# Probabilities as the stationary operand, DMA transposes, single local scores, and layer-norm sums beside the matmuls in a transformer kernel on eight cores

**Profiler page.** One profiled execution on the slowest core, in us unless ns is written; L12 is line 12 of the kernel. 1 busy time (PEld: TensorE's weight loads), 2 busy tenths in 40 slices (PEclk: granted clock), 3 DMA queues, 4 the chain that ended last, 5 costly groups with the idle time before them and its releaser, 6 DMA issues.

```text
span 4322.2 us, 37290 instructions; the slowest of 8 cores (4311.1 to 4322.2 us)
## 1 busy us (share of the span) xinstructions
PE 3116.3 (72%) x11488; PEld 1080.0 (25%) x11488; DVE 1455.0 (34%) x3019; ACT 1031.0 (24%) x1433; POOL 333.3 (8%) x433
## 2 busy tenths in 40 slices
PE   4766676676626667888689699566788885985896
PEld 2312121121102222222134144222222221431342
DVE  2322322112124444444531421244444445224313
ACT  0042425435402222233111110112233321111111
POOL 0000000000003210000010010123000000200110
PEclk9957677777757765555699799777555556986897
DMA  4200000000040010000153041200100010522332
GB/s 123 39 0 0 0 0 1 0 0 1 0 126 20 1 25 1 1 1 1 27 84 49 0 69 25 49 20 1 25 1 1 1 27 13 99 52 49 54 54 63
DMA packets 52812, 119.16 MB, mean 28 GB/s; under 512 B 5884, under 2 KB 6140, under 8 KB 50576
## 3 DMA queue, kind: packets, MB, share of 16 engines
q0 software_dynamic: 43120, 82.93, 11.7%
q1 hardware_dynamic: 9504, 33.85, 2.4%
HBM read 174.07 MB, written 16.78 MB: 44 GB/s over the span
## 4 chain that ended last, share of the span: by engine, by line
PE 63%; DVE 13%; ACT 11%; issue 9%; DMA 3%; DVEq 1%; POOL 0%; ACTq 0%; another core or an unknown queue 0%; POOLq 0%
PE PS L1003 7%; PE PS L1005 7%; PE PS L1017 7%; PE PS L802 5%; PE PS L591 4%; PE PS L785 4%; ACT AR L412 3%; PE PS L748 3%; PE PS L789 3%; PE PS L356 3%; PE PS L468 2%; PE PS L381 2%; ACT AR L218 2%; DMA AR<-fqkv 2%; PE PS L903 2%
## 5 line engine op out<-in xcount | busy, mean ns | idle before, releaser
L1003 PE MATMUL PS<-AR 128*128 128x512 bf16 (+1 forms) x1408 | 544.3, 387 | 46.6 <-DVE AR L986 46.6
L1005 PE MATMUL PS<-AR 128*128 128x512 bf16 (+1 forms) x1408 | 543.6, 386 | 0.0
L845 ACT ACTIVATE AR<-PS 128x512 bf16<-128x512 f32 x448 | 243.3, 594 | 676.5 <-PE PS L789 676.5
L412 ACT ACTIVATE AR<-PS 128x1024 bf16<-128x1024 f32 x320 | 310.1, 1021 | 324.6 <-PE PS L356 203.7
L1017 PE MATMUL PS<-AR 128*128 128x512 bf16 (+1 forms) x1408 | 323.1, 384 | 11.0 <-DVE AR L1047 7.6
L356 PE MATMUL PS<-AR 64*128 64x512 bf16 x640 | 200.9, 493 | 137.0 <-ACT AR L412 87.3
L1047 DVE SCALAR_TENSOR_TENSOR AR<-PS,FBIA,AR 128x512 bf16<-128x512 f32 (+1 forms) x176 | 132.0, 750 | 480.1 <-ACT AR L1032 480.1
L218 ACT ACTIVATE AR<-AR 128x512 bf16<-128x512 bf16 x128 | 80.6, 629 | 706.8 <-DVE AR L951 269.4
L591 PE MATMUL PS<-AR 128*128 128x512 bf16 x512 | 169.9, 501 | 109.8 <-DMA AR<-fqkv 92.0
L802 PE MATMUL PS<-AR 128*65 128x512 bf16 x448 | 239.0, 631 | 11.2 <-DVE AR L873 11.2
L1032 ACT ACTIVATE AR<-PS,FBIA 128x512 bf16<-128x512 f32 (+1 forms) x176 | 120.9, 687 | 528.1 <-PE PS L1005 528.0
(11 more groups left out here) (125 smaller groups left out, 3282.7 us busy)
## 6 DMA issues: line engine op xcount, KB each, us to landing
AR<-fw1p POOLq DMA_DIRECT2D x176, 256.0 KB, 4.5
AR<-fw POOLq DMA_DIRECT2D x42, 256.0 KB, 6.5
XT<-xt SPq DMA_DIRECT2D x8, 1024.0 KB, 31.0
xin_spill<-XT SPq DMA_DIRECT2D x8, 1024.0 KB, 21.7
AR<-rot SPq DMA_DIRECT2D x16, 512.0 KB, 7.6
XT<-xin_spill POOLq DMA_DIRECT2D x32, 256.0 KB, 4.3
out_xt<-XT SPq DMA_DIRECT2D x32, 256.0 KB, 2.4
AR<-fqkv POOLq DMA_DIRECT2D x16, 384.0 KB, 21.7
```

Of the source, the lines that this page charges most:

```text
L412: act.activation(out=e.ptA(side * 2 + p % 2), in_=bank(e, 2 * side, 0, 1024), func=AF.Exp).then_inc(*g.done("p_exp", tc, hp, p, side))
L845: act.activation(out=e.ptF(tj % 2)[:, side * 512:(side + 1) * 512], in_=bank(e, 2 + side), func=AF.Exp).then_inc(*g.done("fp_exp", l, w, h ...
L1003: pe.matmul(out=bank(e, ch, 0, 512, 0, hcs), lhsT=e.w1(c % 3, 0)[:, dc * 128:dc * 128 + hcs], rhs=e.h2n(dc)[:, ch * 512:(ch + 1) * 512], s ...
L1005: i = pe.matmul(out=bank(e, 2 + ch, 0, 512, 0, hcs), lhsT=e.w1(c % 3, 1)[:, dc * 128:dc * 128 + hcs], rhs=e.h2n(dc)[:, ch * 512:(ch + 1) * ...
```

**Starting point.**

| what | us |
|---|---|
| median of three runs | 4323.24 (4322.16 to 4343.24) |
| profiled execution | 4323.8, its span on the slowest core 4322.2 |
| spans of the eight cores | 4311.1 to 4322.2, granted TensorE clock 0.725 to 0.731 |
| TensorE busy (PE) | 3116.3 (72%) |
| VectorE busy (DVE) | 1455.0 (34%) |
| ScalarE busy (ACT) | 1031.0 (24%) |
| GpSimd busy (POOL) | 333.3 (8%) |
| score matmuls of the first attention (L356), first to last start | 211.2 to 1146.2 |
| projection matmuls L591, first start in layer 0 and in layer 1 | 1278.1, 2752.9 |
| window matmuls with v (L802), first to last start, layer 0 | 1561.9 to 2060.4 |
| the same, layer 1 | 3039.6 to 3537.5 |
| first MLP matmuls (L1003), first start, layer 0 and layer 1 | 2161.8, 3637.5 |
| last second-MLP matmul (L1017), start | 4284.5 |

**Reference program.**

```python
# per batch element b: x is [2048, 1024]
# 1. causal attention, 16 heads of 64, over all 2048 tokens
q, k, v = split_heads(x @ Wq.T * dh ** -0.5, x @ Wkv.T)
e = exp(where(causal_mask, mask_value, q @ k.T) - max)
x = layernorm(x + (e @ v / (sum(e) + 1e-8)) @ Wo.T)
x0 = x
# 2. two layers l
for l in range(2):
    h = shift_token(x)                 # the upper half of the features is taken from the token before
    q, k, v = split_heads(h @ wqkv[l])       # 8 heads of 64
    q, k = rotary_xpos(l2norm(q) * q_scale, l2norm(k) * k_scale)
    # windows of 512 tokens; a query sees itself and the 512 keys before it
    attn = softmax(where((i < j) | (i > j + 512) | (j == -1), mask_value, 8 * q @ k.T))
    x = x + (attn @ v) @ wo[l]
    h = layernorm(shift_token(x)) * ln_g[l] + ln_b[l]
    a, g = split(h @ w1[l] + b1[l])          # 2 x 2730
    x = x + (a * gelu(g)) @ w2[l] + b2[l]
out = layernorm(x0 + x)
```

**Patch.** Nearly every function is rewritten; the mathematics stays the same.

- Start: k, v and the first queries go through eight PSUM banks in rotation, emptied by ScalarE and VectorE in turn; x is loaded as bf16 by casting DMAs.
- First attention: exponentials are taken for both heads of a pair in one instruction, blocks above the diagonal are left out, and the product with v has a 128x128 block of probabilities as the stationary operand and 65 columns of v as the moving one. The output has queries on partitions and is normalized there, then turned by four DMA transposes a chunk. Query projection of the next chunk, output projection of the last one and the layer-norm sums are handed out between the score matmuls.
- Projection: q and k columns are reordered so that the rotation is taken between two blocks without a permutation matmul; 128 plain DMAs a layer then move 32-row strips to their places.
- Windowed attention: 64 units a layer (128 queries by a head pair). Scores have queries on partitions and up to 640 keys, and are computed once, with masks added by matmul; the maximum is one reduction of both heads, the exponential also sums, one DMA transpose per unit turns the probabilities, and the product with v follows four units later. Output projection and layer-norm sums of earlier chunks are put between units.
- MLP: the layer-norm sums, squares and outputs of later chunks, and the final layer norm, are put between MLP matmuls; the last block of 42 hidden rows of both halves is one product; w1 has four buffers in place of three.

In the attention over the whole sequence:

```diff
-def pe_pv(pe, e, tc, hp, p, side):
...
-    for u in range(2):
-        tj = 2 * p + u
-        i = pe.matmul(out=bank(e, 4 + side, 0, 512, 0, 65), lhsT=e.vA(tj, 2 * hp + side),
-                      rhs=e.ptA(side * 2 + p % 2)[:, u * 512:(u + 1) * 512],
-                      start=(tj == 0), stop=(tj == 4 * tc + 3))
...
+def pe_scores(pe, e, tc, n, hp, j):
...
+    c0 = max(0, j - 4 * tc) * 128
+    if n > 1:
+        pe.wait_ge(*g.on("p_exp", n - 2))
...
+    for side in range(2):
+        i = pe.matmul(out=bank(e, 2 * (n % 2) + side, c0, 512),
+                      lhsT=kT(e, hp, j * 128, 128, side * 64, side * 64 + 64),
+                      rhs=qA(e, tc, hp, c0, 512 - c0, side * 64, side * 64 + 64), start=True, stop=True)
+    i.then_inc(*g.done("s_mm", n))
+def pe_pv(pe, e, tc, n, hp, j):
...
+    r = max(0, j - 4 * tc)
+    pe.wait_ge(*g.on("p_exp", n))
+    if j >= 4 * tc:
+        pe.wait_ge(*g.on("p_tri", n))
...
+    for side in range(2):
+        for qt in range(r, 4):
+            i = pe.matmul(out=bank(e, 4 + side, qt * 65, qt * 65 + 65), lhsT=pA(e, n, side, qt * 128, 128),
+                          rhs=vA(e, j, 2 * hp + side), start=(j == 0 and qt == 0), stop=(j == 4 * tc + qt),
+                          skip_group_check=True)
+    i.then_inc(*g.done("pv_mm", n))
+def pe_attn_a(pe, e, tc):
+    nj = 4 * tc + 4
+    for n, hp, j in steps(tc):
+        pe_scores(pe, e, tc, n, hp, j)
+        if j == 2:
+            fill = pe_fill_a(pe, e, tc, hp)
+            left = 4 * len(groups(tc, hp))
+            for _ in range(min(left, 4)):
+                next(fill, None)
+            left = max(left - 4, 0)
+        if len(e.late) == 2:
+            pe_pv(pe, e, *e.late.pop(0))
+        e.late.append((tc, n, hp, j))
+        if j > 2:
+            for _ in range(-(-left // (nj - j))):
+                next(fill, None)
+                left -= 1
+        if j == nj - 1:
+            for _ in fill:
+                pass
+    if tc == NCH - 1:
+        for item in e.late:
+            pe_pv(pe, e, *item)
+def act_attn_a(act, e, tc):
...
+    for k, (n, hp, j) in enumerate(steps(tc)):
+        c0 = max(0, j - 4 * tc) * 128
+        act.wait_ge(*g.on("s_mm", n))
+        if n > 2:
+            act.wait_ge(*g.on("pv_mm", n - 3))
+        act.activation(out=pA2(e, n, c0, 512), in_=pair(e, 2 * (n % 2), c0, 512), func=AF.Exp).then_inc(
+            *g.done("p_exp", n))
...
+def sp_oT(sp, e, tc):
+    g = e.g
+    sp.wait_ge(*g.on("o_out", tc, 7))
+    sp.wait_ge(*(g.on("wo_mm", tc - 1, 7) if tc > 0 else g.on("q_mm", 1, 7)))
+    for qt in range(4):
+        sp.dma_start_transpose(out=bf(e, A_OT, 4096).rearrange("p (f c) -> p f c", f=8)[
+            :, :, qt * 128:(qt + 1) * 128], in_=bf(e, A_ON + qt * 2048, 1024)).then_inc(
+            *g.landed("oT_in", tc, qt))
```

In the projection of a layer:

```diff
+def pe_proj(pe, e, l):
+    g = e.g
+    pe.wait_ge(*g.on("fqkv", l))
+    for c in range(NCH):
+        pe.wait_ge(*g.on("h_cast", l, c))
+        if (l, c) == (0, 0):
+            pe_fv(pe, e, l, 0, 0)
+            pe_fv(pe, e, l, 0, 1)
+            pe_tail_a(pe, e)
+        for b in range(4):
+            pe_fqk(pe, e, l, c, b)
+            if b > 0:
+                pe_fss(pe, e, l, c, b - 1)
+            if (l, c, b) == (0, 0, 0):
+                pe_tail_a_end(pe, e)
+        if (l, c) != (0, 0):
+            pe_fv(pe, e, l, c, 0)
+        pe_fss(pe, e, l, c, 3)
+        if (l, c) != (0, 0):
+            pe_fv(pe, e, l, c, 1)
+def sp_move(sp, e, l, c, b):
+    g = e.g
+    n = 4 * c + b
+    sp.wait_ge(*g.on("qk_fin", l, c, b))
+    to = qF if b < 2 else kF
+    for k in range(2):
+        for j in range(4):
+            row = (j % 2) * 64 + k * 32
+            sp.dma_start(out=to(e, 2 * (b % 2) + j // 2, c * 512, 512, row, row + 32),
+                         in_=stage(e, n)[j * 32:(j + 1) * 32, k * 512:(k + 1) * 512]).then_inc(
+                *g.landed("moved%d" % (n % 2), *((l, n) if (k, j) == (1, 3) else (l, n, k, j))))
```

In the windowed attention:

```diff
-def pe_max(pe, e, l, w, hp):
...
-                masked = s1 == nj or (ti >= 4 and s0 == 0)
-                pe.matmul(out=e.ps[:, c0 + s0:c0 + s1],
-                          lhsT=e.qT(hp)[side * 64:side * 64 + 64, ti * 128:(ti + 1) * 128],
-                          rhs=e.kTf(hp)[side * 64:side * 64 + 64, tj0 * 128 + s0: tj0 * 128 + s1],
...
-def pe_win_scores(pe, e, l, w, hp, tj):
...
-            pe.wait_ge(*g.on("fp_exp", l, w, hp, tj - 1, side))
-        pe.matmul(out=bank(e, 2 + side), lhsT=e.kTf(hp)[side * 64:side * 64 + 64, tj * 128:(tj + 1) * 128],
-                  rhs=e.qT(hp)[side * 64:side * 64 + 64, w * 512: w * 512 + 512], start=True, stop=False)
-    for side in range(2):
-        for r in range(ka, kb + 1):
-            i = pe.matmul(out=bank(e, 2 + side, r * 128, (r + 1) * 128), lhsT=e.SEL4B[:, r * 128:(r + 1) * 128],
-                          rhs=e.negmr[side], start=False, stop=(r == kb))
...
-def pe_win_pv(pe, e, l, w, hp, tj):
...
-            pe.wait_ge(*g.on("fo_num", l, *((w, hp - 1) if hp > 0 else (w - 1, 3)), side))
-        pe.matmul(out=bank(e, 4 + side, 0, 512, 0, 65), lhsT=e.vF(tj, 2 * hp + side),
-                  rhs=e.ptF(tj % 2)[:, side * 512:(side + 1) * 512], start=(tj == tj0),
-                  stop=(tj == 4 * w + 3)).then_inc(*g.done("fpv_mm", l, w, hp, tj, side))
+def pe_unit(pe, e, l, n, ti, hp):
+    g = e.g
+    k = nkeys(ti)
+    t0 = max(ti - 4, 0) * 128
+    if n > 1:
+        pe.wait_ge(*g.on("fp_exp", l, n - 2, 1))
+    def mask(side, c0, what, start):
+        pe.matmul(out=scores_at(e, n, side, k, c0, c0 + 128), lhsT=e.IDENT, rhs=what, start=start,
+                  stop=False, skip_group_check=True)
+    def scores(side, c0, c1):
+        rows = (side * 64, side * 64 + 64)
+        return pe.matmul(out=scores_at(e, n, side, k, c0, c1), lhsT=qF(e, hp, ti * 128, 128, *rows),
+                         rhs=kF(e, hp, t0 + c0, c1 - c0, *rows), start=False, stop=True,
+                         skip_group_check=True)
+    if k == 640:
+        mask(0, 0, e.OLD, True)
+        mask(0, 512, e.NEW, True)
+        mask(1, 0, e.OLD, False)
+        mask(1, 512, e.NEW, True)
+        scores(0, 512, 640).then_inc(*g.done("sc_a", l, n))
+        scores(0, 0, 512)
+        scores(1, 128, 640)
+        pe.wait_ge(*g.on("sc_a", l, n))
+        scores(1, 0, 128).then_inc(*g.done("sc_mm", l, n))
+    else:
+        mask(0, k - 128, e.NEW, True)
+        mask(1, k - 128, e.NEW, True)
+        scores(0, 0, k)
+        scores(1, 0, k).then_inc(*g.done("sc_mm", l, n))
+def pe_unit_pv(pe, e, l, n, ti, hp):
+    g = e.g
+    nb = nkeys(ti) // 128
+    pe.wait_ge(*g.on("pt%d" % (n % 3), l, n))
...
+        h = 2 * hp + side
+        for b in range(nb):
+            i = pe.matmul(out=bank(e, 6, h * 64, h * 64 + 64),
+                          lhsT=ptbuf(e, n, 1280)[:, (side * nb + b) * 128:(side * nb + b + 1) * 128],
+                          rhs=vF(e, ti - nb + 1 + b, h, 64), start=(h == 0 and b == 0), stop=(b == nb - 1),
...
+    i.then_inc(*g.done("fpv_mm", l, n))
+def pe_attn_f(pe, e, l):
...
+    late = []
+    for n, ti, hp in UNITS:
+        c, k = n // 16, n % 16
+        pe_unit(pe, e, l, n, ti, hp)
+        if n >= LAG:
+            pe_unit_pv(pe, e, l, *late.pop(0))
+        late.append((n, ti, hp))
+        if c > 1 and k < 8:
+            if k == 0:
+                pe.wait_ge(*g.on(*freed))
+            pe_stat(pe, e, ("F", l, c - 2), k, *tail_bufs(e, k), 7)
+            freed = ("ln_var", "F", l, c - 2)
+        if c > 0:
+            for dc in FWO_AT.get(k, ()):
+                pe_fwo(pe, e, l, c - 1, dc, freed)
+                freed = ("fwo_x", l, c - 1, dc)
...
+def dve_unit(dve, e, l, n, ti, hp):
+    g = e.g
+    k = nkeys(ti)
+    dve.wait_ge(*g.on("sc_mm", l, n))
+    o = 1536 * (n % 2)
+    step = 896 if k == 640 else 1024
+    both = e.ps[:, o: o + 2 * step].rearrange("p (s c) -> p s c", s=2)[:, :, 0:k]
+    dve.tensor_reduce(out=nm2(e, n), in_=both, axis=AX.X, op=ALU.max, negate=True).then_inc(
+        *g.done("s_max", l, n))
+def act_attn_f(act, e, l):
...
+    for n, ti, hp in UNITS:
...
+        k = nkeys(ti)
+        if n > 2:
+            act.wait_ge(*g.on("pt%d" % (n % 3), l, n - 3))
+        act.wait_ge(*g.on("s_max", l, n))
...
+        for side in range(2):
+            act.activation(out=pbuf(e, n, side, k), in_=scores_at(e, n, side, k, 0, k), func=AF.Exp,
+                           bias=nm(e, n, side), accum_out=den(e, ti, 2 * hp + side, 1)).then_inc(
+                *g.done("fp_exp", l, n, side))
...
+def sp_attn_f(sp, e, l):
+    g = e.g
+    for n, ti, hp in UNITS:
+        k = nkeys(ti)
+        sp.wait_ge(*g.on("fp_exp", l, n, 1))
+        if n > 5:
+            sp.wait_ge(*g.on("fpv_mm", l, n - 6))
+        sp.dma_start_transpose(out=ptbuf(e, n, 2 * k).rearrange("p (b c) -> p b c", c=128),
+                               in_=pbuf(e, n, 0, 2 * k)).then_inc(*g.landed("pt%d" % (n % 3), l, n))
...
```

(116 more changed lines are left out.)

2003 lines of the change are left out of this document (1054 added, 949 removed).

**Effect.** The kernel now needs 44.9% less time.

The kernel after takes 2391.12 us (median of ten runs, 2388.25 to 2576.86); the ratio to the kernel before, run beside it on the same chip, is 0.5509, 95% interval 0.5488 to 0.5530. The profiled execution took 2390.51 us, its span on the slowest core 2388.9. Some executions of every kernel here were disturbed; the ratios leave them out.

What follows compares the result with a forecast made beforehand. TensorE was taken to bound the kernel, through stages that keep it waiting or slow: 160 + 500 + 2 x (130 + 260 + 505) + 20 = 2,470 us, plus some 70 for seams, gives 2,540 us, range 2,330 to 2,950.

Steps and rivals of the forecast that it cites:

- The first attention takes 500 us, and TensorE ends last, as the clock sinks: First attention: 500 us against about 1,070 before, TensorE ending last because thin use of the array sinks the clock below full.
- the upper price: First attention, product with v: a weight load's 128 ns for each of 2176 products, 279 us in all.
- Windows with output projection take 260 us a layer: Window stage with output projection: 260 us a layer against about 540 before.
- The loop of scores, maximum and exponentials: Windows, per unit with two sets of banks: about 2.1 us at full clock, 2.6 to 4 at half, unless transposes set the pace.
- The way to the other side: Windows: 128 transposes of 128x1280 take 17 us or more each in series, adding about 1,800 us; kernel near 4,350 us.
- MLP 505 us a layer, last norm 20 us: MLP: 2,080 matmuls are 464 us, with sums and output projection 505 a layer, against 640 to 690; last layer norm 20 us.
- The reason given, norms no longer between matmuls: MLP: 505 us a layer against 640 to 690, as the layer norms no longer stand between.
- 130 us for a projection: Projections: 384 matmuls 86 us, VectorE's 64 passes 48 us and as much again; 130 us a layer against about 285.
- Start 160 us, 70 us for seams: Start: 576 matmuls are 129 us, 160 with first loads; some 70 us for seams between stages that won't close.

**Why the prediction was right, and which of its terms was not.**

The forecast was 2,540 us with 2,330 to 2,950 as the range, by a sum over stages; the kernel took 2391.12 us, 0.5509 (0.5488 to 0.5530) of the kernel before. The direction and the range hold. The main cause of the outcome is that work between engines which ran in a row, at the seams of head pairs, chunks and MLP halves, is gone or lies beside other work, and with it went 365 of TensorE's 418 idle us in the first attention. That stage alone gave 708 of 1,933 us. With the old normalization chain, the strict order of head pairs, the projections in blocks, v stationary and the blocks above the diagonal all back, the kernel took 2778.46 us, and the time from the first to the last score matmul, which had gone from 935 to 379 us, rose again to 766. Of 556 us, 387 are so shown by a run.

- **The first attention takes 500 us, and TensorE ends last, as the clock sinks.** The size of this step failed: the stage took 382 us. The term that was mis-sized is the price of TensorE's work. The prediction priced a product of 65 columns between 28 and 128 ns, 61 to 279 us for all 2176, beside 121 us of scores and 100 us of projections; its 500 us are what these come to with the upper price. In the chain of waits below (kernel after, start and length; L521 product with v, L502 scores), eight products take 0.35 us at full clock and 0.55 at half, 44 and 69 ns each, so 96 to 150 us for all. It priced two score matmuls in a row; a pair takes 0.32 us at full clock and 0.54 at half, while one full matmul of 128 rows takes 0.214 us (280 in 60 us). It also counted 448 projection matmuls here; 384 stand in this stage, and the last 64 run in the next. The rest of the step is borne out in part: the clock was 0.89, below full, and of the chain of waits 61% are matmuls and 21% exponentials, so TensorE did end last for the most part. A key block without a projection is 0.67 us of TensorE at full clock and 1.09 at half, beside 1.03 us of exponentials; with four projection matmuls 0.86 us come on top. What the lower clock costs in this stage, no run separates.

```profile
277.45 0.32 PE PS L502 x2
277.77 0.35 PE PS L521 x8
...
506.45 0.54 PE PS L502 x2
506.99 0.55 PE PS L521 x8
```

- **What the form of the product is worth.** With v stationary and 512 columns moving, as before, the kernel took 2400.02 us, 9 us more. The probabilities as the stationary operand do not shorten the stage by more than these 10 us; what they allow is an output with queries on partitions, whose normalization is three short VectorE operations in place of a chain of over 5 us. Putting that old chain alone on top of the four other undone things cost 179 us for 32 head pairs. The prediction had no term for it.
- **Windows with output projection take 260 us a layer.** 244 and 257 us. The loop of scores, maximum and exponentials that it named is about half of the path: with the scores computed twice, both stages grew by 48 us. In the chain of waits of layer 0 masks and scores are 19%, the maximum 17%, the exponentials 11%; output projection, layer-norm output, squares and norm sums, put between the units, are another 19%, of which the loop as forecast had nothing. A unit took 3.8 us on average, inside the 2.6 to 4 us of the forecast. The stages run at a granted clock of 0.61 to 0.64, as forecast below full.
- **128 transposes in series could cost 17 us each.** The way to the other side did not come near: a transpose of 128x1280 takes 3.0 us to land, four in a row hold their queue for 12.2 us, and without any of them the kernel took 2388.9 us, the same within its interval of some 20 us; its windows were 16 us shorter in both layers together. The Trainium skill (VectorE: DVE Perf Modes, "The three transpose paths") has 1309 ns for one 128x128 block by this path; an estimate by that page is 13 us for ten in series. This trace bears out neither that estimate nor the 17 us, which no row showed: ten blocks in one instruction take 3.0 us, 0.30 us each, and the measurement decides.
- **MLP 505 us a layer, last norm 20 us.** 501 us in layer 0 and 541 us with the last norm in layer 1, 12 us above the sum. A stretch of 60 us holds 280 matmuls there, at full clock. The reason given, norms no longer between matmuls, is shown for the two norms a layer at the middle: with them apart again, the kernel took 2477.26 us, 86 more. The norms ahead of the first half, which with the output projection took some 100 us a layer before, have no run.
- **130 us for a projection.** 156 and 112 us, the first with the last output projection of the attention in it, 268 against 260.
- **Start 160 us, 70 us for seams.** 174 us, and one seam of 23 us, where TensorE waits for weights of the first layer (18.4 us of it in the chain of waits). The terms add up: -118 for the first attention, -47 for seams, -19 for windows, +13 start, +8 projections, +12 MLP, -151 in all, which is 2,540 less 2,389.

What stays open: 169 us between the run with these five things back (2778.46 us) and the kernel before, from first to last scores. From the periods of head pairs in the two traces, some 62 us of it are inside head pairs and about 100 us in the three seams of chunks, where the kernel before alternates output projection with cast, square and sums; no run separates these. The part inside head pairs is the price of a key block, 1.28 us before and 1.0 us in that run. Before, the scores of a head wait until the exponentials have emptied the one set of banks it has, 87.3 us of TensorE's waits against 37.3 us in that run, which still has two sets; this is read from code and waits and is not shown by a run. For the windows only the scores have a run of their own. That the saved columns of the transposed second set, of the small matmuls that added the maximum, and of the 512-column product with v make up the rest is read from the code and the stage's busy time (455 to 136 us), not shown by a run. Nor has any run put back the some 100 us a layer that output projection and layer norms stood alone ahead of the MLP, or anything in the projections, which gave 108 and 207 us.

**What to carry to other kernels.**

Fit the period of the repeated unit against its length: 9.8 us + 1.28 us a block says that the most is to be had from the intercept, the chain between units, and not from the matmul inside; put one thing back at a time to see which part of either it was. Choose the orientation of an intermediate by what its consumer's chain needs (denominators as a column, one per partition, take operations of 0.2 us; as a row of 1024 elements, over 1 us each) and not by TensorE's price. Work put beside a stage is free only while its own waits are not on the path: a norm sum that waits for a square, in sixteen of 64 units, stood in the windows' chain and kept TensorE waiting for 43.7 us of the 244.

**What the runs showed of the hardware that was not expected.**

- The share of time in which TensorE is busy did not tell the granted clock. In the windows of the kernel before it was 0.53 with PE busy for 455 of 601 us; in the first attention, with the projections in blocks, the strict order of head pairs, v stationary and the blocks above the diagonal back, it was 0.81 with PE busy for 398 of 512 us, about the same share. In the first attention of the kernel after it was 0.89 with products of 65 moving columns, and 0.97 with up to 512; but PE was then busy for 325 of 360 us in place of 307, so no run here separates the form of the matmuls from how busy the engine was.
- Two matmuls of 512 columns that contract over 64 rows each, in different halves of the array, follow each other in pairs every 0.32 us at full clock, where two of 128 rows take 0.43. The Trainium skill (TensorE: Matmul & The Clock Gate, "Part 3: Packing small matmuls") says that such matmuls run concurrently, nearly in the time of one; this trace agrees: from the start of the first to the end of the second a pair lasts 0.39 us, and one such matmul 0.38. But the next instruction starts 0.32 us after the pair does, 1.5 times the 0.214 us of a single one of 128 rows.
- A small matmul with a new 128x128 stationary operand is 44 ns apart from the next at full clock and 69 ns at half, so reloading the array for 65 columns cost far less than the 128 ns that the prediction took from the duration of a weight load.
